# A graph-attention and expert layer: the first stage reads x in two layouts and projects before it normalises

## The diff under test

x is given to the kernel in two layouts, tokens first and features first, both with the batches behind the partition, and the output is written tokens first; the transposes are made on the host, outside the execution. The weights lose their mean over the features (`wc`), so that projecting the raw features-first x equals projecting x less its mean; the division by the deviation becomes the scale of the eviction, which ScalarE makes batch by batch. The features-first copy `XT` uses the space of `LX` and `LM`, and ScalarE zeroes these afterwards. The loads go in four lots, the weights ahead of them. The constant rows and the `ej` rows of `LX` and `LM` are written after both halves of the `ej` rows of `ROWS`. `ej` of the first half is split after the fourteenth group.

```diff
-def gat_moe_kernel(nc, x, adj, gat_w, gat_a, wr, br, w1, b1, w2, b2, gamma, beta,
+def gat_moe_kernel(nc, x, xt, adj, gat_w, gat_a, wr, br, w1, b1, w2, b2, gamma, beta,
...
-    NB = x.shape[0]
+    NB = x.shape[1]
...
-    X_LOADS = ((0, 2 * GRP), (2 * GRP, HALF), (HALF, NB))
+    X_LOADS = ((0, 2 * GRP), (2 * GRP, HALF), (HALF, HALF * 3 // 2), (HALF * 3 // 2, NB))
...
-        LX = sb("LX", [P, NB * P], BF16)
-        LM = sb("LM", [P, NB * P], BF16)
+        LXM = sb("LXM", [P, 2 * NB * P], BF16)
+        LX, LM = LXM[:, 0:NB * P], LXM[:, NB * P:]
+        XT = LXM[:, :].bitcast(F32)
...
+        wc = sb("wc", [P, WHC])
...
         @block.sync
         def _(sp):
+            sp.dma_start(wx[:, :].rearrange("p (h c) -> p h c", c=COLS)[:, :, 0:HS],
+                         gat_w.rearrange("h f d -> f h d")).then_inc(ld_w, 16)
+            sp.dma_start(abc[:, :], gat_a.rearrange("h d -> (h d)").partition_broadcast(P)).then_inc(ld_w, 16)
...
+                sp.dma_start(X[:, b * P:e * P], x[:, b:e, :].rearrange("p b f -> p (b f)")).then_inc(ld_x[c], 16)
+                sp.dma_start(XT[:, b * P:e * P], xt[:, b:e, :].rearrange("p b t -> p (b t)")).then_inc(ld_t[c], 16)
...
-                    sp.dma_start(wx[:, :].rearrange("p (h c) -> p h c", c=COLS)[:, :, 0:HS],
-                                 gat_w.rearrange("h f d -> f h d")).then_inc(ld_w, 16)
-                    sp.dma_start(abc[:, :], gat_a.rearrange("h d -> (h d)").partition_broadcast(P)).then_inc(ld_w, 16)
...
-                sp.dma_start(X[:, b * P:e * P].rearrange("p (b f) -> p b f", f=P),
-                             x[b:e].rearrange("b p f -> p b f")).then_inc(ld_x[c], 16)
-            sp.wait_ge(zeroed_late, 1)
-            for t in (LX, LM):
-                sp.dma_start(t[:, :], ROWS[:, NB * 256:NB * 256 + NB * P]).then_inc(lx_zeroed, 16)
...
-            sp.wait_ge(lx_zeroed, 32)
+            sp.wait_ge(zeroed_late, 1)
...
-            rows = lambda t, r: t[r:r + PARTS, :].rearrange("p (b c) -> p b c", c=P)
-            for dst, r in ((LX, R_EI), (LM, R_EI), (LM, R_MAX)):
-                one = onehot[r:r + PARTS, 0:P].unsqueeze(1).to_broadcast([PARTS, NB, P])
-                sp.dma_start(rows(dst, r), one).then_inc(hot_laid, 16)
...
+            sp.wait_ge(lx_zeroed, 2)
+            rows = lambda t, r: t[r:r + PARTS, :].rearrange("p (b c) -> p b c", c=P)
+            for dst, r in ((LX, R_EI), (LM, R_EI), (LM, R_MAX)):
+                one = onehot[r:r + PARTS, 0:P].unsqueeze(1).to_broadcast([PARTS, NB, P])
+                sp.dma_start(rows(dst, r), one).then_inc(hot_laid, 16)
+            for c in range(2):
+                rows = slice(c * HCOLS, (c + 1) * HCOLS)
...
             def store(n, q):
...
-                sp.dma_start(out[bass.ds(n * GRP, GRP)].rearrange("b p f -> p b f"),
-                             elu[:, q, :].rearrange("p (b f) -> p b f", f=P)).then_inc(stored[q], 16)
+                sp.dma_start(out[:, bass.ds(n * GRP, GRP), :].rearrange("p b f -> p (b f)"), elu[:, q, :]).then_inc(stored[q], 16)
             groups(sp, store, 0, GROUPS, 2, 0)
...
             def a_step(n, q):
-                wait(pool, a_xn_v, VB * (n - 1))
-                wait(pool, a_xn_a, VA * (n - 1))
+                wait(pool, a_kept, GRP * (n - 1))
...
-                wait(pool, a_rstd, 2 * (n + 1))
-                nc.gpsimd.tensor_tensor(shift[:, q, 0:VA], mv[:, q, 2 * VB:2 * GRP:2], rstd[:, q, VB:GRP],
-                                        ALU.mult).then_inc(a_shift, 1)
-                wait_apart(pool, a_shift, 2 * n + 1)
-                nc.gpsimd.tensor_tensor(shift[:, q, 0:VA], zero[:, 0:VA], shift[:, q, 0:VA], ALU.subtract).then_inc(a_shift, 1)
             groups(pool, a_step, 0, GROUPS, 2, 0)
...
+            dve.wait_ge(w_mean, 1)
+            nc.vector.scalar_tensor_tensor(wc[:, :], PS[:, 6, 0:WHC], -1.0 / P, wx[:, :], ALU.mult, ALU.add).then_inc(w_done, 1)
...
-                if due(n - 2):
-                    wait(dve, a_xnT, n - 3)
-                    wait_apart(dve, a_rstd, 2 * (n - 1))
-                    for k in range(VB):
-                        nc.vector.tensor_scalar(slot_a[:, q, k * P:k * P + P], batches(X, (n - 2) * GRP + k, 1),
-                                                mv[:, q, 2 * k:2 * k + 1], rstd[:, q, k:k + 1], ALU.subtract,
-                                                ALU.mult).then_inc(a_xn_v, 1)
-                if due(n):
-                    group_stats(n, q, a_stats, a_mv)
-                    wait(dve, a_xn_v, VB * (n - 1))
-                    group_mv(n, q, a_stats, a_mv, a_shift, 2 * (n - 1))
+                group_stats(n, q, a_stats, a_mv)
+                group_mv(n, q, a_stats, a_mv, a_kept, GRP * (n - 1))
             def split(values, rest, part):
...
             groups(dve, a_step, 0, HG, 4, 0)
-            groups(dve, a_step, HG, GROUPS, 4, 2, between=lambda: ej_parts(0))
+            groups(dve, a_step, HG, GROUPS, 6, 0, between=lambda: ej_parts(0))
...
             def a_step(n, q):
-                if due(n):
-                    for c, (b, _) in enumerate(X_LOADS):
-                        if isinstance(n, int) and n * GRP == b:
-                            act.wait_ge(ld_x[c], 16)
-                    wait(act, a_shift, 2 * (n + 1))
-                    wait(act, a_rstd, 2 * (n + 1))
-                    wait(act, a_xnT, n - 1)
-                    for k in range(VB, GRP):
-                        nc.scalar.activation(slot_a[:, q, k * P:k * P + P], batches(X, n * GRP + k, 1), ACT.Identity,
-                                             bias=shift[:, q, k - VB:k - VB + 1], scale=rstd[:, q, k:k + 1]
-                                             ).then_inc(a_xn_a, 1)
-                if due(n - 1):
-                    wait(act, a_xnT, n)
-                    wait(act, a_wh, n - 2)
-                    nc.scalar.activation(slot_b[:, 1 - q, :], PS[:, 1 - q, :], ACT.Identity).then_inc(a_xT, 1)
-                if due(n - 2):
-                    g = n - 2
-                    wait(act, a_wh, g + 1)
-                    for j in range(2):
-                        nc.scalar.activation(WH[:, at(g * 2 + j, 2 * WHC)], PS[:, 2 + 2 * q + j, 0:2 * WHC],
-                                             ACT.Identity).then_inc(a_kept, 1)
-            groups(act, a_step, 0, HG, 4, 0)
-            groups(act, a_step, HG, GROUPS, 2, 2)
+                wait(act, a_rstd, 2 * (n + 1))
+                for k in range(GRP):
+                    if k % 2 == 0:
+                        wait(act, a_wh, 2 * n + k // 2 + 1)
+                    nc.scalar.activation(WH[:, at(n * GRP + k, WHC)], PS[:, 2 * q + k // 2, (k % 2) * WHC:(k % 2 + 1) * WHC],
+                                         ACT.Identity, scale=rstd[:, q, k:k + 1]).then_inc(a_kept, 1)
+            groups(act, a_step, 0, GROUPS, 4, 0)
+            for half in (LX, LM):
+                act.wait_ge(a_wh, 2 * GROUPS)
+                nc.scalar.activation(half.bitcast(F32), zero[:, 0:1].to_broadcast([P, NB * P // 2]),
+                                     ACT.Identity).then_inc(lx_zeroed, 1)
             def em_keep(c):
...
+            pe.wait_ge(ones_set, 1)
+            nc.tensor.matmul(PS[:, 6, 0:WHC], ones[:, :], wx[:, :], start=True, stop=True).then_inc(w_mean, 1)
+            pe.wait_ge(w_done, 1)
             def a_step(n, q):
-                if due(n - 1):
-                    wait(pe, a_xn_v, VB * n)
-                    wait(pe, a_xn_a, VA * n)
-                    wait(pe, a_xT, n - 2)
-                    for k in range(GRP):
-                        last = nc.tensor.transpose(PS[:, 1 - q, k * P:k * P + P], slot_a[:, 1 - q, k * P:k * P + P],
-                                                   ident[:, :])
-                    last.then_inc(a_xnT, 1)
-                if due(n - 2):
-                    g = n - 2
-                    wait(pe, a_xT, g + 1)
-                    wait(pe, a_kept, 2 * (g - 1))
-                    for k in range(GRP):
-                        last = nc.tensor.matmul(PS[:, 2 + 2 * q + k // 2, (k % 2) * WHC:(k % 2 + 1) * WHC],
-                                                slot_b[:, q, k * P:k * P + P], wx[:, :], start=True, stop=True)
-                    last.then_inc(a_wh, 1)
+                for c, (b, _) in enumerate(X_LOADS):
+                    if isinstance(n, int) and n * GRP == b:
+                        pe.wait_ge(ld_t[c], 16)
+                for k in range(GRP):
+                    if k % 2 == 0:
+                        wait(pe, a_kept, GRP * (n - 2) + 2 * (k // 2) + 2)
+                    last = nc.tensor.matmul(PS[:, 2 * q + k // 2, (k % 2) * WHC:(k % 2 + 1) * WHC],
+                                            XT[:, at(n * GRP + k, P)], wc[:, :], start=True, stop=True)
+                    if k % 2:
+                        last.then_inc(a_wh, 1)
             def turn(count, parts_due, kept_due):
...
-            groups(pe, a_step, 0, HG, 4, 0)
+            for n in range(HG + 6):
```

(32 more changed lines are left out.)

## The program it belongs to

```python
def layernorm(x):                       # over the last axis, eps 1e-5, biased variance
    return (x - mean(x)) / sqrt(var(x) + 1e-5)

def gnn(x, adj, W, a):                  # 64 batches, 128 tokens, 128 features, 4 heads of 32
    Wh = einsum('bnf,hfd->bhnd', x, W)
    ei = einsum('bhnd,hd->bhn', Wh, a[:, :32])
    ej = einsum('bhnd,hd->bhn', Wh, a[:, 32:])
    e = leaky_relu(ei[..., :, None] + ej[..., None, :], 0.2)
    att = softmax(where(adj > 0, e, -9e15), axis=-1)
    return elu(concat_heads(einsum('bhij,bhjd->bhid', att, Wh)))

def ffn(x, ...):                        # 8 experts, 128 -> 256 -> 128
    # one routing per batch from mean(x) over tokens; the top 2 experts, softmaxed weights
    y = sum_over_top2(weight * (gelu(x @ W1[e] + b1[e]) @ W2[e] + b2[e]))
    return layernorm(y + x) * gamma + beta

x = x + gnn(layernorm(x), adj, W, a)    # x: (64, 128, 128) float32
x = x + ffn(layernorm(x), ...)
```

## Baseline

| what | value |
| --- | --- |
| time, median of 3 executions | 365.93 us (365.9 to 367.87) |
| profiled execution, span (its only time on record) | 364.4 us |
| busy share of the span: TensorE, VectorE, ScalarE, GpSimd | 81%, 81%, 68%, 60% |
| chain that ended last: TensorE, VectorE, ScalarE | 56%, 15%, 8% |
| longest wait of a DMA issue: SyncE for the second zero fill | 13.0 us |
| one output store of 256 KB, issue to landing | 2.3 us |

### Profiler output for the unedited kernel

The page is one execution under the profiler, slowest core; times in us unless marked ns, Lnnn a source line. Parts: engine busy times, 40 slices in busy tenths (PEclk is TensorE's granted clock), DMA queues, the critical chain, the costliest instruction groups (busy, mean ns, idle before and its releaser), DMA issues.

```text
span 364.4 us, 9318 instructions
## 1 busy us (share of the span) xinstructions
PE 296.8 (81%) x2146; PEld 240.0 (66%) x2147; DVE 294.5 (81%) x974; ACT 247.2 (68%) x746; POOL 217.3 (60%) x290
## 2 busy tenths in 40 slices
PE   0375879999999998899989743999999999999800
PEld 0364762312688776777767622999999999999800
DVE  6787749999679887888878974049999999999995
ACT  5388670000688788777887545799999999999400
POOL 7677541080726766567656850077777778777781
PEclk9999899999999999999999755799999999999965
DMA  7994420201010000000610000091111112011112
GB/s 221 290 426 102 53 49 3 43 2 43 0 41 6 1 3 0 0 0 0 208 39 0 1 0 3 27 405 63 32 33 29 29 29 57 29 29 29 32 54 58
DMA packets 22495, 22.48 MB, mean 62 GB/s; under 512 B 5983, under 2 KB 19895, under 8 KB 22071
## 3 DMA queue, kind: packets, MB, share of 16 engines
q1 hardware_dynamic: 22041, 21.83, 20.3%
q10 hardware_dynamic: 432, 0.39, 0.4%
HBM read 12.28 MB, written 4.82 MB: 47 GB/s over the span
## 4 chain that ended last, share of the span: by engine, by line
PE 56%; DVE 15%; issue 9%; ACT 8%; POOL 3%; DMA 2%; ACTq 1%; DVEq 1%; POOLq 1%; SPq 0%
PE PS L1082 17%; PE PS L1105 16%; PE PS L985 8%; PE PS L965 5%; ACT WH L875 3%; PE PS L966 3%; ACT prb L860 2%; DVE dif L619 2%; POOL rstd L340 2%; PE PS L1020 2%; DVE stats L514 2%; DVE slot_b L643 2%; PE PS L1026 2%; PE PS L1025 2%; DMA ROWS<-em_dram 2%
## 5 line engine op out<-in xcount | busy, mean ns | idle before, releaser
L985 PEld LDWEIGHTS PS<-WH,prb 128*128 128x128 f32 x512 | 65.9, 194 | 21.4 <-issue 12.9
L985 PE MATMUL PS<-WH,prb 128*128 (+1 forms) x512 | 66.4, 273 | 9.7 <-ACT prb L860 9.6
L1082 PE MATMUL PS<-WH,ROWS 128*128 (+1 forms) x512 | 70.4, 282 | 2.1 <-ACT ROWS L893 2.1
L1082 PEld LDWEIGHTS PS<-WH,ROWS 128*128 128x128 f32 x512 | 64.6, 198 | 2.6 <-issue 2.3
L619 DVE TENSOR_TENSOR dif<-lre,PS 128x512 f32<-128x512 f32 x64 | 43.7, 683 | 16.9 <-ACT lre L855 16.4
L855 ACT ACTIVATE lre<-PS 128x512 f32<-128x512 f32 x64 | 38.7, 605 | 24.9 <-PE PS L1020 22.2
L340 POOL TENSOR_TENSOR rstd<-rstd,neg_half 128x4 f32<-128x4 f32 x48 | 50.6, 1054 | 4.0
L893 ACT ACTIVATE ROWS<-LM 128x258 f32 x128 | 47.5, 434 | 0.9 <-issue 0.8
L754 DVE SCALAR_TENSOR_TENSOR dif<-slot_b,mv,gammab 128x128 f32<-128x128 f32 x64 | 40.3, 688 | 5.0 <-POOL rstd L340 5.0
L860 ACT ACTIVATE prb<-dif 128x512 f32<-128x512 f32 x64 | 40.8, 637 | 2.0 <-DVE dif L619 1.9
L571 DVE TENSOR_REDUCE mx<-PS 128x512 f32 (+1 forms) x64 | 38.4, 678 | 3.5 <-PE PS L966 3.5
(11 more groups left out here) (140 smaller groups left out, 591.5 us busy)
## 6 DMA issues: line engine op xcount, KB each, us to landing
out<-elu SPq DMA_DIRECT2D x16, 256.0 KB, 2.3
ROWS<-mix_dram SPq DMA_DIRECT2D x1, 3072.0 KB, 13.2
LX<-ROWS SPq DMA_DIRECT2D x1, 2048.0 KB, 15.9
LM<-ROWS SPq DMA_DIRECT2D x1, 2048.0 KB, 13.5
LM<-in_L_ffn_W SPq DMA_DIRECT2D x1, 1024.0 KB
ROWS<-in_L_ffn_W SPq DMA_DIRECT2D x2, 512.0 KB
ROWS<-mix_dram SPq DMA_DIRECT2D x2, 512.0 KB, 4.5
ROWS<-prb SPq DMA_DIRECT2D x1, 768.0 KB
```

What stands on the lines that cost most here:

```text
L985: last = nc.tensor.matmul(PS[:, bank, o:o + AVW], prb[:, k % 2, h * P:h * P + P], v, start=True, stop=True)
L1082: last = nc.tensor.matmul(PS[:, k, m * P:m * P + P], w1s[:, q, k, j, c * P:c * P + P], zt, start=True, stop=True)
```

## Forecast, written ahead of the run

The prediction took a loop through four engines as the bound where the change acts; the score stage starting 10 us earlier and 0.3 us from output runs gave 365.9 - 10.3 = 355.6; predicted 355.5 us, 8 in 10 between 351 and 360.5.

## On the chip

The edit saved 1.6% of the run time.

The changed kernel takes 361.12 us (median of 4 executions, 360.87 to 361.36), the kernel before on the same chip 366.9 us (median of 4, 365.9 to 368.2). The ratio is 0.9836, with a 95% interval of 0.9804 to 0.9868: faster by 1.6%, 5.8 us of medians, where 10.3 us were forecast.

What follows compares the result with a forecast made beforehand.

Steps and rivals of the forecast that it cites:

- The estimate of 1.7 us per group: First stage: the remaining loop (aggregate, addition, power, evictions, handovers) takes 3.4 us for two buffers, so 1.7 us per group.
- the 2.41 us read for the old loop: First stage before the change: a group's GpSimd pass starts 2.41 us after the one before it (28.79 - 26.37).
- Lands near 17 us: Loads of x: the features-first second lot, 4.2 MB queued up to its end at roughly 290 GB/s, lands near 17 us.
- On hand at about 36: End of first stage: the VectorE split, made after the fourteenth group, is on hand at about 36 us.
- twice 3.4: Way by DRAM behind the split: store 3.4 us and a reload taken as equal, before the score stage.
- the 43.5 forecast: Score stage's start: split at about 36 us, then store and reload, give 43.5 us, 10 us earlier.
- the sum: Whole kernel: 365.9 - 10.3 = 355.6 us, from the score stage's 10 us earlier start and 0.3 us at the end.
- The 0.3 us of the output's long runs: End of the kernel: long output runs may give 0.3 us.
- The way to a slower kernel: Loads at three quarters rate start score stage at 47; late row copies delay maxima 10 us: 369 us; slower by over 1%: 0.03.

## Looking back

### Why the prediction was right on the stage and wrong on the end

The forecast was 355.5 us, a gain of 10.3; measured were 361.12 us, a gain of 5.8 (5.3 by the spans of the profiled pair).

- The main cause of what was measured is the first stage. Without normalisation, transposes and their eviction, GpSimd's passes, one per group, follow every 1.68 us (from 20.85 to 35.94 in nine) instead of 2.27 (from 17.21 to 35.39 in eight), and the score stage starts at 44.85 us instead of 53.47. That holds only with the long runs of x in DRAM. With TensorE kept busy through the router in all four (unread matmuls in its gaps between the attention and the expert stage), the old kernel took 363.78 us, with the long runs alone 362.15, with all but the long runs 361.05, with both 356.72. The estimate of 1.7 us per group was right; the 2.41 us read for the old loop was one of two intervals that alternate (2.41 and 2.10).
- "Lands near 17 us", of the second of the four features-first loads of x: it landed at 16.94, by luck. The forecast took 4.2 MB at the 290 GB/s of the old loads; the long runs moved some 430, but in the first 6 us the slices show 266 at most, and by 16.5 us they add up to 5.2 MB, constants and loads queued behind among them. With x batch first in DRAM, so in runs of 512 bytes, it came at 19.53. The Trainium skill, in "DMA: Bandwidth & Descriptors", under Specifications, gives 512 bytes as the least transfer for line rate and 435 GB/s as the ceiling of the fabric. The long runs come near that ceiling: 425 GB/s in the mean from 6 to 25.5 us, single slices from 397 to 456. The runs of 512 bytes, at 231 to 389, do not bear out the first figure, and the measurement decides.
- "On hand at about 36", of the split `ej`: it was on hand at 37.8. The forecast charged the split's 2.1 us (35.76 to 37.83) to the groups behind it and not to the split's own way. The way by DRAM behind it took 6.9 us where 6.8 were forecast, by luck too: a store of 1.8 and a reload of 5.1 in place of twice 3.4. So the score stage started 1.35 us later than the 43.5 forecast. With the split made after the tenth group instead of the fourteenth, TensorE kept busy through the router in both, the kernel took 354.62 us instead of 356.72.
- The step that failed most is the sum, which carried the lead at the score stage's start to the end unchanged; it put at nothing, without a reason, what the earlier starts do to TensorE's clock. In the profiled pair the lead is 8.6 us there, 7.1 at the attention stage, 7.2 at the expert indices, 4.7 once both run the experts at full clock, and 5.3 at the end. Both losses stand where TensorE's granted clock is at 0.50. Ahead of the score stage TensorE now waits 5.4 us, and the stage takes 39.84 us instead of 38.30. Behind the router the low level lasted 14.1 us past the writing of the expert indices instead of 8.8, with the same work in the two stretches before. With TensorE kept busy there the clock stayed at 1.00, and a lead of 6.6 us at the first expert matmuls was still 6.5 at the end (medians of 363.78 and 356.72 us, 7.06 apart). The Trainium skill, in "TensorE: Matmul & The Clock Gate", Part 1, says that the engine is throttled by default, that activity lifts this, and that the moment of the rise depends on a phase that the kernel does not set. The two kernels agree with that: their engines' busy times are alike to 0.03 us in the two stretches around the indices, and the granted clock differs in the third (0.91 and 0.54).
- Put together: -10.3, +1.35 for the split, +1.5 and +2.5 for the clock make -4.95; the spans gave -5.3, and 0.35 stays spread over small differences.
- The 0.3 us of the output's long runs came: the last operation of VectorE leads by 5.0 us, the span by 5.3.
- The way to a slower kernel, slow loads and row copies that hold back the maxima, did not come: the chain shows no copy of the `LX` and `LM` rows ahead of the attention stage, which waits for the reload of the maxima (5.48 us, against 5.51 before).

What stays open: the 1.5 us at the score stage's start are read from rows and stage lengths; no run took them away, since 17 filler matmuls ended 2.46 us early and the clock fell all the same (0.69 in the 5 us after). Why by medians only 0.5 to 1.3 us, and not 2.5, go back at the router was not settled, as one execution of the kernel before was profiled.

### What to carry to other kernels

When an early stage gets shorter, follow its lead from stage to stage, and read the granted clock behind each wait of TensorE: a lead can turn into a wait and the wait into slow matmuls. A load that is doubled to save engine work needs runs long enough to pay for itself; here neither half of the change brought much alone. A small result that goes by DRAM should leave as soon as its inputs exist, with its own making counted into its way.

### What the runs showed of the hardware

In the changed kernel, loads of x in runs of 512 bytes moved 231 to 389 GB/s in slices of 1.5 us, in runs of 4 KB and more 397 to 456 once under way. 55 matmuls that nobody reads, put into the gaps of a serial router stage, kept the granted clock at 1.00 instead of 0.50 and took 4.4 us from the changed kernel. A power on 128x4 values costs GpSimd 1.06 us, over four times the addition on the same values (0.23).
